# A Mamba, FFN and attention block on one core: tail reordered, b2 added by TensorE

**Trace summary.** How to read it: one execution, slowest core, us unless ns; L and a number is a source line. 1 busy time by engine, 2 the same in 40 slices (tenths; PEclk the granted TensorE clock), 3 DMA queues, 4 the chain that set the end, 5 groups by cost and what they waited for, 6 DMA issues and landing times. The chain is left out here.

```text
span 465.1 us, 4869 instructions
## 1 busy us (share of the span) xinstructions
PE 377.9 (81%) x1392; PEld 217.3 (47%) x1392; DVE 378.2 (81%) x645; ACT 254.6 (55%) x443; POOL 258.5 (56%) x259
## 2 busy tenths in 40 slices
PE   1959979978884995778799959998978877799794
PEld 0414434433431444554355425653646564577663
DVE  5989989997896998698999996999965983456465
ACT  2265678544556476554656643554565773434472
POOL 4818857765594992158777863778653505000530
PEclk9979979998899898779999988998999999999987
DMA  6235413460041233001212240000000000000001
GB/s 188 66 105 165 144 49 138 136 177 5 0 134 52 91 99 90 1 0 47 90 45 92 86 95 1 1 1 0 2 0 0 24 0 23 1 1 1 0 1 46
DMA packets 18027, 25.54 MB, mean 55 GB/s; under 512 B 2192, under 2 KB 7120, under 8 KB 18000
## 3 DMA queue, kind: packets, MB, share of 16 engines
q1 hardware_dynamic: 18000, 25.23, 17.9%
HBM read 23.92 MB, written 1.31 MB: 54 GB/s over the span
## 5 line engine op out<-in xcount | busy, mean ns | idle before, releaser
L505 POOL TENSOR_TENSOR prod<-hs,c_all 128x512 f32<-128x512 f32 x128 | 163.2, 1298 | 81.5 <-DVE hs L965 61.2
L1313 PE MATMUL ps<-prod,ident 128*128 128x512 f32 x256 | 131.6, 637 | 7.3 <-DVE y L984 6.2
L663 ACT ACTIVATE ps<-delta,a_sb 128x512 f32<-128x512 f32 x128 | 87.9, 691 | 73.7 <-DVE hs L965 73.1
L965 DVE TENSOR_TENSOR_SCAN hs<-ps,state,dbu 128x512 f32<-128x512 f32 x64 | 78.2, 1264 | 8.2 <-issue 7.7
L965 DVE TENSOR_TENSOR_SCAN hs<-ps,dbu 128x512 f32<-128x512 f32 x64 | 74.3, 1205 | 6.1 <-ACT ps L663 2.8
L1313 PEld LDWEIGHTS ps<-prod,ident 128*128 128x128 f32 x256 | 51.0, 202 | 57.8 <-issue 40.5
L948 DVE TENSOR_TENSOR dbu<-ps,du 128x512 f32<-128x512 f32 x112 | 72.0, 678 | 4.0 <-PE ps L1307 3.1
L456 POOL TENSOR_TENSOR rstd<-var_eps,minus_half 128x4 f32<-128x4 f32 (+1 forms) x15 | 16.8, 1121 | 98.2 <-DVE var_eps L830 93.7
L1307 PE MATMUL ps<-b,bsel 96*128 96x512 bf16 x64 | 26.1, 408 | 34.6 <-DVE dbu L948 32.6
L1377 PE MATMUL ps<-w_sb,u 128*128 128x128 f32 x256 | 40.5, 308 | 14.1 <-DVE u L1028 14.0
L1377 PEld LDWEIGHTS ps<-w_sb,u 128*128 128x128 f32 x256 | 36.9, 217 | 25.4 <-DVE u L1028 21.5
(11 more groups left out here) (123 smaller groups left out, 515.0 us busy)
## 6 DMA issues: line engine op xcount, KB each, us to landing
c_all<-bc_scratch SPq DMA_DIRECT2D x32, 512.0 KB, 3.7
b_rows<-bc_scratch SPq DMA_DIRECT2D x4, 1024.0 KB, 8.4
out_dram<-x_tok SPq DMA_DIRECT2D x4, 256.0 KB, 2.3
x_tok<-ttn_a_hidden_states_dram SPq DMA_DIRECT2D x2, 256.0 KB, 3.3
hs<-in_L_attn_a_conv_w_dram SPq DMA_DIRECT2D x1, 512.0 KB, 5.1
x_tok<-ttn_a_hidden_states_dram SPq DMA_DIRECT2D x1, 512.0 KB, 4.2
w_sb<-in_L_ffn_W_dram SPq DMA_DIRECT2D x2, 256.0 KB, 3.8
win_sb<-in_L_attn_a_W_in_dram SPq DMA_DIRECT2D x1, 256.0 KB, 4.2
```

Of the source, the lines that this page charges most:

```text
L505: g.tensor_tensor(prod[:, sl, :], hs[:, sl, :], c_row, ALU.mult).then_inc(prod_ready, 1)
L663: s.activation(ps[:, DA + h, :], delta[:, b, h, c * CH:(c + 1) * CH], ACT.Exp, scale=a_sb[:, h, bass.ds(i * NPT + r, 1)]).then_inc(dA_read ...
L965: v_.tensor_tensor_scan(hs[:, sl, :], ps[:, DA + h, :], dbu[:, sl, :], initial, ALU.mult, ALU.add)\
L1313: mm(ps[:, YY + h, :], ident[:, :], prod[:, (2 * r + h) % SLOTS, :], start=is0(i) and r == 0, stop=True, skip_group_check=True).then_inc(y ...
```

**Starting point.**

| What | Value |
|---|---|
| Median of three runs | 467.49 us |
| Profiled execution, its own time | 466.86 us |
| Its span in the trace | 465.1 us |
| TensorE (PE) busy | 377.9 us (81%) |
| VectorE (DVE) busy | 378.2 us (81%) |
| ScalarE (ACT) busy | 254.6 us (55%) |
| GpSimd (POOL) busy | 258.5 us (56%) |

**Reference program.**

```python
x = x + mamba(layernorm(x), ...)      # E = 256 channels, 16 states, scan over 1024 tokens
x = x + ffn(layernorm(x), W1, b1, phases, q_real, q_imag, W2, b2)
x = x + attention(layernorm(x), W_query, W_key, W_value)
x = x + ffn(layernorm(x), W1, b1, phases, q_real, q_imag, W2, b2)   # the same weights

def ffn(x, ...):                      # 128 -> 512 -> 128
    hidden = x @ W1 + b1
    imag = w_imag * sin(theta + hidden * 0.1)
    quantum_phase = cos(theta) * w_real + sin(theta) * w_imag
    return relu(hidden + quantum_phase * imag * 0.1) @ W2 + b2

def attention(x, ...):                # softmax over axis 1, the queries
    attn = softmax(q @ k.T / sqrt(128), axis=1)
    return einsum('bij,bie->bje', attn, v)
```

**Modification.**

- In `HALVES` norm2 (1, 1) comes ahead of norm4 (0, 1): the last group of the long FFN stage is now norm4 (0, 1), which no later half of that stage needs.
- The turns and projections of halves 8 and 9 (attention of element 1) move into the long FFN stage; their copies on ScalarE are placed one or two units after the turns. Half 10 is turned, and unit 24's product up is made, before the last tile's attention output.
- VectorE, not GpSimd, normalises halves 6, 8, 9 and 11. Moments are made at other places.
- b2 is no longer added to x by GpSimd; TensorE starts each group's sum with ident times b2 spread over four tiles.
- The outputs of a group are added two units behind its last, not four.
- In the scans the gate comes between the products dbu and the scan of state 1; one convolution half (x, 3, 1, 1) and one dt product move to places inside a scan step; `add_mamba`, `b3_rest` and `b3_low` move.

```diff
-    [("x", 3, 1, 1)],
+    [],
...
-    [("dt", 3, 1), ("softplus", 2), ("b3_mid", 2)],
+    [("softplus", 2), ("b3_mid", 2)],
...
 HALVES = [("norm2", 0, 0), ("norm2", 0, 1), ("norm3", 0, 0), ("norm3", 0, 1), ("norm4", 0, 0), ("norm2", 1, 0),
-          ("norm4", 0, 1), ("norm2", 1, 1), ("norm3", 1, 0), ("norm3", 1, 1), ("norm4", 1, 0), ("norm4", 1, 1)]
+          ("norm2", 1, 1), ("norm4", 0, 1), ("norm3", 1, 0), ("norm3", 1, 1), ("norm4", 1, 0), ("norm4", 1, 1)]
...
+MIDWAY = {17: [("x", 3, 1, 1)], 24: [("dt", 3, 1)]}
...
+FIXED = {("out", 2): SIDE + 2, ("half", 4): SIDE + 2, ("half", 10): DA}
...
# GpSimd
-            def add_b2(g_):
...
-            add_b2(0)
             root(ROOTS_FIRST + 1)
-            add_b2(1)
...
-                if m == 26:
+                if m == 23:
                     normalise(4)
-            normalise(5)
-            for g_, following in ((2, ()), (3, (6,)), (4, (7,)), (5, (8, 9, 10)), (6, (11,)), (7, ())):
-                add_b2(g_)
-                for i in following:
-                    normalise(i)
+                elif m == 28:
+                    normalise(5)
+            root(ROOTS_FIRST + 6)
+            normalise(7)
+            root(ROOTS_FIRST + 8)
+            root(ROOTS_FIRST + 9)
+            normalise(10)
+            root(ROOTS_FIRST + 11)
...
# ScalarE
-            half_turned(4)
+                if m == 27:
+                    half_turned(4)
             def aside(n):
-                if n == 4:
+                if n == 1:
                     half_turned(5)
-                elif n == 5:
-                    mamba_out(2 * NCH - 1)
                 elif n == 7:
                     half_turned(6)
-                elif n == 11:
+                elif n == 10:
                     half_turned(7)
-                elif n == 18:
+                elif n == 14:
                     half_turned(8)
+                elif n == 15:
+                    qkv_copy(1, 0, 0)
+                elif n == 16:
+                    qkv_copy(1, 0, 1)
+                    qkv_copy(1, 0, 2)
+                elif n == 17:
+                    half_turned(9)
+                    qkv_copy(1, 1, 0)
             ffn((2, 3, 4, 5), aside)
             exp_tables()
-            qkv_copies(1, 0)
-            half_turned(9)
-            qkv_copies(1, 1)
+            qkv_copy(1, 1, 1)
+            qkv_copy(1, 1, 2)
...
# VectorE
+                if q % NCH and i * NPT + r == 1:
+                    gate(q - 1)
                 scan(q, i, r)
...
-                late = {0: (1, 4), 2: (4,), 6: ()}[groups[0]]
-                lag = {0: 2, 2: 4, 6: 4}[groups[0]]
+                late = {0: (1, 4), 2: (1,), 6: ()}[groups[0]]
+                lag = {0: 2, 2: 2, 6: 2}[groups[0]]
...
-                if (n, j) == (1, 1):
+                if (n, j) == (1, 3):
                     gate(2 * NCH - 1)
-                elif (n, j) == (4, 0):
+                elif (n, j) == (3, 1):
+                    add_mamba(2 * NCH - 1)
+                    half_norm(6)
+                elif (n, j) == (4, 1):
+                    half_normalise(6)
+                elif (n, j) == (5, 0):
                     dve.wait_ge(attn_added, TILES)
-                elif (n, j) == (5, 3):
-                    add_mamba(2 * NCH - 1)
-                for i, turn0 in ((6, 4), (7, 7), (8, 15)):
+                elif (n, j) == (11, 3):
+                    half_normalise(8)
+                elif (n, j) == (14, 0):
+                    half_norm(9)
+                elif (n, j) == (15, 1):
+                    half_normalise(9)
+                for i, turn0 in ((7, 6), (8, 10)):
                     norm_aside(i, turn0, n, j)
             ffn((2, 3, 4, 5), aside)
-            half_norm(9)
...
-            dve.wait_ge(attn_added, TILES + HT)
-            half_norm(10)
-            turned(2 * TILES - 2, 0)
-            add_attention(2 * TILES - 2, 0, 6)
-            turned(2 * TILES - 1, 1)
-            add_attention(2 * TILES - 1, 1, 7)
+                    if J == TILES + HT - 1:
+                        dve.wait_ge(attn_added, TILES + HT)
+                        half_norm(10, (0,))
+                    elif J == TILES + HT:
+                        half_norm(10, (1, 2))
+            for par in range(2):
+                turned(2 * TILES - 2 + par, par)
+            for par in range(2):
+                add_attention(2 * TILES - 2 + par, par, 6 + par)
...
                 norm_aside(11, 0, n, j)
+                if (n, j) == (1, 1):
+                    half_normalise(11)
...
# TensorE
+                    if f == 0:
+                        mm(ps[:, SUM[g_ % 2], :].rearrange("p (i d) -> p i d", d=D), ident[:, :],
+                           b2_sb[:, :].unsqueeze(1).to_broadcast([P, TPC, D]), start=True, stop=False, skip_group_check=True)
+                    pe.wait_ge(act_ready, U + 1)
...
-                if groups[0] == 6:
-                    up(units[0], units[0])
...
-                elif (n, j) == (3, 2):
-                    half_turn(5)
-                    up(12, 8)
-                    up(13, 8)
-                elif (n, j) == (4, 0):
+                elif (n, j) == (2, 0):
                     project_y(2 * NCH - 1)
-                elif (n, j) == (6, 0):
+                elif (n, j) == (5, 1):
                     half_turn(6)
                 elif (n, j) == (9, 0):
                     half_turn(7)
-                elif (n, j) == (17, 0):
+                elif (n, j) == (12, 1):
                     half_turn(8)
-            ffn((2, 3, 4, 5), aside, EH * 2 * NCH, (2, 3))
-            qkv(1, 0)
+                elif (n, j) == (13, 2):
+                    qkv(1, 0, k=False, v=False)
+                elif (n, j) == (14, 2):
+                    qkv(1, 0, q=False)
+                elif (n, j) == (15, 1):
+                    half_turn(9)
+                elif (n, j) == (16, 1):
+                    qkv(1, 1, k=False, v=False)
+            ffn((2, 3, 4, 5), aside, EH * 2 * NCH)
...
-            half_turn(9)
-            qkv(1, 1, k=False, v=False)
...
-                turn_probs(TILES + j, j % 2, 4, True)
+                if j < TILES - 1:
+                    turn_probs(TILES + j, j % 2, 4, True)
                 if j + 2 < TILES:
                     scores1(j + 2)
-                if j == TILES - 1:
-                    pe.wait_ge(attn_added, TILES + j)
+                elif j == TILES - 2:
                     half_turn(10)
+                    turn_probs(TILES + j + 1, 1, 4, True)
+                else:
+                    up(6 * FC, 6 * FC)
                 p_v(TILES + j, j % 2, 6 + j % 2, 2)
```

More of the change, by code:

```diff
@@ L118, in key_tile_at @@
     return KEY.index(m - after) if m - after in KEY else None
+MIDWAY = {17: [("x", 3, 1, 1)], 24: [("dt", 3, 1)]}
 NORM_PARTS = 3
 for _p in range(NORM_PARTS):
-    BESIDE[22].append(("half_norm", 0, _p))
+    BESIDE[24].append(("half_norm", 0, _p))
 def side_use(step):
@@ L140 @@
     sum((side_use(s) for s in TURN_FIRST + ALONE), [])
-    + sum((side_use(s) for n in range(NST + 4) for s in BESIDE[n]), []) + [("out", 0, 1)]
-    + sum((side_use(s) for n in range(NST + 4, 2 * NST) for s in BESIDE[n]), []) + [("out", 1, 1)]
+    + sum((side_use(s) for n in range(NST + 4) for s in MIDWAY.get(n, []) + BESIDE[n]), []) + [("out", 0, 1)]
+    + sum((side_use(s) for n in range(NST + 4, 2 * NST) for s in MIDWAY.get(n, []) + BESIDE[n]), []) + [("out", 1, 1)]
     + [("half", 1, 1), ("half", 2, 1), ("qkv", (0, 0), 3), ("half", 3, 1), ("qkv", (0, 1), 3), ("out", 2, 1),
@@ L151 @@
     for _i in range(_n):
-        _bank = SIDE + 2 if (_s, _b) == ("out", 2) else SIDE + (BANK[-1] - SIDE + 1) % 3 if BANK else SIDE
+        _bank = FIXED.get((_s, _b), SIDE + (BANK[-1] - SIDE + 1) % 3 if BANK else SIDE)
         BEFORE.append(len(BANK) - BANK[::-1].index(_bank) if _bank in BANK else 0)
@@ L288, in build @@
         root_ready = sem("root_ready")
-        x_added = sem("x_added")
         wconv_ready = sem("wconv_ready")
@@ L572, in silu_sin_tables, with copy_out @@
                 s.preload_act_table_set("silu_and_others")
-            def copy_out(use, dsts, bias=None, func=None, uses=1):
+            def copy_out(use, dsts, bias=None, func=None, uses=1, first=0):
                 for t, dst in enumerate(dsts):
-                    w = FIRST[use] + t
+                    w = FIRST[use] + first + t
                     act.wait_ge(side_filled, w + 1)
@@ L591, in half_turned @@
                 _, b, h = HALVES[i]
-                copy_out(("half", i), [xT_of(b)[:, cols(h)]], uses=2 if i == 1 else 1)
+                copy_out(("half", i), [xT_of(b)[:, cols(h)]], uses=2 if i in (1, 6) else 1)
             def step(name, k, *args):
@@ L707, in ffn, with qkv_copy @@
                         silu_sin_tables()
+            def qkv_copy(b, h, j):
+                dst = (qT(b)[:, cols(h)], kT(b)[:, cols(h)], flat(vt[:, h * HT:(h + 1) * HT, :]))[j]
+                copy_out(("qkv", (b, h)), [dst], first=j)
             def qkv_copies(b, h):
```

(75 more changed lines are left out.)

**Outcome.** New time over old: 0.9472, so faster.

The changed kernel takes 443.62 us (median of four runs, 440.85 to 444.70), the kernel before 467.22 us beside it. The ratio is 0.9472, 95% interval 0.943 to 0.9514: 24.7 us less by the ratio (the two medians differ by 23.6), where 16.5 us were forecast. The profiled execution took 444.70 us, the slowest of the four; its span is 442.9 us, 22.2 us under that of the kernel before. In one experiment two of five executions count as slow, over 1.5% above the fastest of the five.

A forecast was written before the change was run, and what follows sets the result against it. Bounds: the ScalarE, VectorE and TensorE round in the long FFN stage, and behind it chains with one engine at work at a time. Sum: 467.5 - 13 + 2 - 4.5 - 1 = 451 us, range 445 to 459.

The forecast's parts named there:

- the scans: Scans: counted as nothing, since the gates move by under a microsecond and b2 leaves GpSimd.
- all early stages: Early stages: 1 us less for their freed waits.
- The gap behind the long FFN stage: Between the last activation (380.86) and the first probabilities' turns (401.85): 21 us, gain 13 by running half 9's work inside the FFN.
- What was to remain: In that gap: last product down, four half scores, one maximum of 1.24 and one exponential, about 8 us.
- The stage: Long FFN stage, groups 2 to 5: 2 us longer, taking in b2, four projections and three normalisations.
- The end: Behind the last maximum at 426.55: 4 to 5 us less, from earlier tenth-half work and VectorE normalising the last half.
- b2 in TensorE: Near the long FFN stage's end: b2 four times and four projections more on TensorE, about 1 us each.

**Why the prediction was right in direction and too small in size.**

The forecast was 451 us, range 445 to 459; measured were 443.6 us, against 467.2 for the kernel before. Times of kernels with something put back are given by their ratios to those 467.2 us, and the changed kernel is then 442.5. A piece is 512 tokens of one batch element, scanned state by state; pieces 0 and 1 belong to element 0, pieces 2 and 3 to element 1, and state 2 to 3 is the time between the starts of these two scans.

**The main cause of the gain, as far as the runs show one, is four moves in the scans, and the forecast put the scans at nothing.** It said that in the scans it counted nothing, since the gates (VectorE's products that read a finished piece's sums) move by under a microsecond, and put 1 us down for all early stages. In the traces the scans end 13.0 us earlier (323.6 instead of 336.6 us). With four moves put back together (the gates, one convolution half and one dt product, ScalarE's copies at the start of piece 2, the addition of the first Mamba output with the moments of the first half) the changed kernel takes 453.6 us instead of 442.5: 11.1 us of the 24.7, uncertain by 2.2. The ninth half and four projections, put back behind the long FFN stage, account for 4.9 us alone and 3.1 on top of the four moves. 10.5 us belong to the rest of the change and were not taken apart.

**The step that failed was to price a move by how far the instruction itself moves on its own engine, and to price only the gates.** The gate moved by 2.5 us on VectorE. But TensorE waited for it: it was idle for 3.15 us, and then its next eight records took 6.7 us at a granted clock of 0.53 instead of 3.7 at the full clock, with the scores and VectorE's maximum behind them. In piece 3 that stretch, state 2 to state 3, fell from 8.8 to 4.9 us. The gates alone do not carry the gain all the same: with them put back alone the scans ended 2.9 us later, and the time was 0.8 us longer, uncertain by 3.9. The other three moves had no price in the forecast, and the largest step of the 11.1 us came with one of them: with the first three put back the kernel took 447.3 us, with the addition and moments as well 453.6.

**No single one of these moves carries it.** Put back alone, the gates cost 0.8 us, the convolution and dt product 3.2 us, the addition and moments 0.1 us (uncertain by 3.9, 2.8 and 2.3 us, with both intervals taken in). The copies were not tried alone; with them back the first four states of piece 2 took 15.7 us instead of 13.1. In piece 1 the gate and the convolution are substitutes: ScalarE's copy, two table loads of 1.28 us and the SiLU come in time with either one early, and state 2 to 3 takes 6.7 to 7.3 us. With both late it takes 9.2 us at the full clock (two traces) and up to 12.2 where the clock fell. The addition and moments, 2.4 us on VectorE, cost 4.0 to 5.5 us of the scan from state 5 to 9 when the gate and the convolution are late, 2.1 us in the changed kernel. The three tried singly add up to 4 us of the 11.1.

**A part of the 11.1 us is where TensorE's clock fell.** Two traces have all four moves put back and so the same scans; in one of them pieces 2 and 3 take 3.8 us longer, at a granted clock of 0.93 instead of 1.00 and 0.97. The 453.6 us are those of the kernel with the lower clock. No run separates this from the order of work.

**The gap behind the long FFN stage was mis-sized by a misread row.** The forecast took 380.86 us for the end of the last activation and the gap for 21 us, with 8 us remaining. At 380.38 VectorE ran the activation of unit 21; two more follow, and the last ended at 385.60. So the gap, up to the turns of the first probabilities, was 16.3 us and is now 8.6: a gain of 7.7 us, not 13. What was to remain, 8 us, was right to 0.6 us. The stage grew by 1.5 us, as against 2 forecast; VectorE, busy 5.16 of 10 us in its middle before, was busy 9.13 with the normalisations in it. With the ninth half and the projections put back behind the stage the kernel takes 4.9 us more.

**The end was about right.** Forecast were 4 to 5 us behind the last attention's maximum. The traces show 3.3 us less from the last maximum to the last output (35.7 and 32.4 us), with the last product down at the lower clock in both. Of seven other traces with the same end six have the clock full over the last product and 31.5 us, 4.2 us less than before; one has 32.4 again. No run isolated this part.

**b2 in TensorE costs about what was said:** each product has two records, 1.02 us together, and the stage grew by 1.5 us with four of them in it. That they hide is not shown, as b2 was not put back alone.

By the two traces, which are 22.2 us apart, the term for the scans was too small by 12 us, and 1.4 us between the scans and the long stage had no term; the gap and the stage together gave 6.2 us instead of 11, and the end 1.6 instead of 4.5, since its start ran at the lower clock. The errors went both ways and partly cancelled; that the outcome lay only 1.4 us under the range is in part luck.

One microsecond of what the early addition and moments cost is a slower instruction behind them. `b3_rest`, VectorE's subtraction of two SBUF tiles of 96x512, takes 1.78 to 1.79 us where GpSimd starts a product at the same moment, 0.80 us where that product has run for 1.0 us, and 0.68 to 0.69 us where no instruction of GpSimd runs. GpSimd's pair of products takes 2.94 us beside either of the first two, and 2.49 to 2.50 in most other places. The Trainium skill, "SBUF — State Buffer", section "Who interferes with whom", says that a VectorE instruction with two inputs in SBUF contends with a GpSimd instruction that reads SBUF; by that rule, the trace agrees.

TensorE's granted clock over the sums and scores was 1.00 with the early gate and 0.53 behind the idle 3.15 us. The Trainium skill, "TensorE: Matmul & The Clock Gate", section "What's actually happening", has the idle array at 1.2 GHz; the trace agrees that the fall follows the idle time. It does not follow it each time: in piece 1 five traces have the late gate's idle time, 3.04 to 3.05 us, and the granted clock over the next 6.6 us was 0.54, 0.74, 0.78 and twice 1.00.

**What to carry to other kernels.**

Price a moved instruction by the engine that waits for it, and what stands in that engine's queue behind it, not by its own shift: look at each idle bracket of TensorE that one VectorE instruction ends. Put filler work (additions, moments) into a wait that the same engine has anyway, here the two table loads and the softplus of ScalarE, not in front of a stretch that the engine leads. Where several moves free the same chain, undo them together as well as singly, for each one hides what the others are worth.

**What the runs showed of the hardware that was not expected.**

- A wait of 3.15 us of TensorE was followed by work at about half the clock for 6.7 us (3.78 us for four records of 512 columns, 1.98 at the full clock). That cost TensorE 3.0 us more, about the wait over again. Of six traces with this wait in piece 3 four have state 2 to 3 at 8.7 to 8.8 us, and two, where the clock was low for less of it, at 7.5; with the early gate it is 4.9. In piece 1, behind a wait of 3.04 to 3.05 us, the same stretch took 9.2 us in the two traces without a fall, and 10.6, 10.9 and 12.2 in the three with one.
- Where the clock falls differs from run to run of the same kernel, and the time with it, by 0.6 to 9.7 us: the moved addition and moments alone gave 458.04 to 467.72 us in five runs. The mean granted clock does not order the kernels: 0.958 in the changed one, 0.968 with gates, convolution and copies put back, which is 4.8 us slower.
- A table load of ScalarE took 1.28 us; it began 0.01 to 0.02 us behind the instruction ahead of it, and the next activation 0.01 to 0.02 us behind the load. The Trainium skill, "ScalarE: Activation LUTs", section "What ACT_TABLE_LOAD costs", has about 1283 ns for the load, which the trace shows, and about 1380 ns of drain, which these rows do not show.
